# Two phases of a graph network re-ordered: zero-padded operands, the inverse transform a group ahead, s a step ahead of the distances

## The diff under test

Graph phase: TensorE's order was xnT(g+1), forward transform(g), messages' sum(g), s(g+1), messages and conv1(g+1), mask(g+1), distances(g+1). It becomes messages and conv1(g), mask(g), xnT(g+1), distances(g), forward transform(g), s(g+1), messages' sum(g). ScalarE's and VectorE's lists are re-ordered to match, and the bias product takes 128 rows (126 of them zero) in place of 2.

Gates phase: the inverse transform is done a group ahead, between the products of the states and the rank, and its last product takes 128 rows (104 of them zero, zeroed once) in place of 24. VectorE adds x2 and picks the experts ahead of the layer norm's statistics, and takes the sum of the variance and epsilon over from GpSimd. ScalarE copies xn2T at the start of the next step. GpSimd issues one scatter earlier.

Expert phase: TensorE's loop is unrolled 16 times in place of 8.

```diff
-        back_h, back_l, back_rest = table[:, 0:P], table[:, P:2 * P], table[0:3 * LR, 2 * P:3 * P]
+        back_h, back_l, back_rest = [table[:, n * P:(n + 1) * P] for n in range(3)]
-        bias_rows = sb("bias_rows", [2, 2, P], F16)
+        bias_rows = sb("bias_rows", [P, 2, P], F16)
...
+            link(pool.memset(bias_rows[:, :, :], 0.0))
...
+                if u == YREST_FREE:
+                    pool.memset(yrest_both, 0.0).then_inc(yrest_zeroed, 1)
...
# GpSimd, gates
-                scatter(range(1, 2))
+                scatter(range(1, 3))
                 if st.has(-2):
-                    after_apart(pool, ln2_stats, g(-2) + 1)
-                    pool.tensor_scalar(varpb, mvb[p][:, :, 1], EPS, None, ALU.add).then_inc(ln2_var, 1)
                     after_apart(pool, ln2_var, g(-2) + 1)
                     pool.tensor_tensor(rstdb[p], varpb, half[:, :], ALU.pow).then_inc(ln2_power, 1)
-                scatter(range(2, 4))
+                scatter(range(3, 4))
...
# ScalarE, graph: h1(g), xTh(g+1), xT(g+1), kern(g), msg(g), Hh(g), sL/sR(g+1), nmph(g)
                 if st.has(0):
-                    after(act, dist_ps, g(0) + 1)
-                    after(act, A_ready, g(0))
-                    act.activation(kern, bank[3][:, :], ACT.Exp, scale=-1.0).then_inc(kern_ready, 1)
+                    after(act, msg_conv1_ps, g(0) + 1)
+                    after(act, spec_ready, g(0))
+                    act.activation(h1, msg_conv1[:, :, 1, :], ACT.Relu, scale=1.0 / WS).then_inc(h1_ready, 1)
...
# VectorE, graph: xTl(g+1), A(g), xn(g+2), Hl(g), sR(g+1), statistics(g+3), nmpl(g)
+                if st.has(1):
+                    l = st.lane(1, LANES)
+                    after(dve, xT_ready, g(1) + 1)
+                    dve.tensor_tensor(xTl[l], xT[l], xTh[l], ALU.subtract).then_inc(xTl_ready, 1)
                 if st.has(0):
                     after(dve, kern_ready, g(0) + 1)
...
# VectorE, gates: rhn, npre(-1), ysum(0), max, index(-4), x2(-2), negmax, picks(-4), yl(0),
# statistics(-2), counted(-4), varpb(-2), zd(-1), placed, carry(-4), gru(-1), the small ones(-4)
...
# TensorE, graph
+                if st.has(0):
+                    l, p = st.lane(0, LANES), st.side(0)
+                    after(pe, h1_ready, g(0))
+                    after(pe, msg_ready, g(0))
...
+                        pe.matmul(msg_conv1[:, b0:b0 + 2, :, :], ones[:, :], bias_rows[:, :, :].unsqueeze(1).to_broadcast([P, 2, 2, P]), start=True, stop=False)
...
                 if st.has(1):
                     after(pe, xn_ready, g(1) + 1)
...
                 if st.has(0):
+                    after(pe, sLR_ready, g(0) + 1)
+                    after(pe, sR_ready, g(0) + 1)
+                    for b in range(GB):
+                        cols = slice(b * P, (b + 1) * P)
+                        ins = pe.matmul(bank[3][:, cols], sL[0:67, cols], sR[0:67, cols], start=True, stop=True)
+                    ins.then_inc(dist_ps, 1)
...
                         ins = pe.matmul(spec_ps[:, b, :], h1[:, b, :], forward[:, :], start=True, stop=True)
                     ins.then_inc(spec_ready, 1)
+                if st.has(1):
+                    l = st.lane(1, LANES)
+                    after(pe, xTl_ready, g(1) + 1)
+                    after(pe, kern_ready, g(0) + 1)
+                    pe.matmul(bank[3][0:67, :], wseh[:, :], xTh[l], start=True, stop=False)
...
+                if st.has(0):
                     after(pe, msg_ready, g(0) + 1)
                     after(pe, A_ready, g(0) + 1)
                     after(pe, nmpl_ready, g(0))
...
# TensorE, gates: hn(0), logits(-4), products of the states(0), then
+                if st.has(1):
+                    q = st.lane(1, 2)
+                    after(pe, y_landed[q], (st.turn(1, 2) + 1) * 64)
+                    after(pe, ysum_ready, g(1))
+                    for b in range(GB):
...
+                        ins = pe.matmul(o, yrest[q][:, b, :], back_rest, start=False, stop=True)
+                    ins.then_inc(conv2_ps, 1)
                 if st.has(-4):
                     rest(st, 6)
                     after(pe, picks_ready, g(-4) + 1)
...
# TensorE, experts
-            tile_loop(pe, tile_body)
+            tile_loop(pe, tile_body, unrolled=2 * TU)
```

More of the change, by code:

```diff
@@ L237, in build @@
         NW = -(-(NFREQ - 2) // 2)
+        YREST_FREE = 14
         neg = [carve(2 * P).bitcast(F16).rearrange("p (h f o) -> p h f o", h=2, f=2) for _ in range(NWR)]
@@ L246, in build @@
         yg = [carve(W, F16).rearrange("p (b h o) -> p b h o", h=2, o=P) for _ in range(2)]
-        yrest = [carve(W // 2, F16).rearrange("p (b o) -> p b o", o=P) for _ in range(2)]
+        yrest_both = carve(W, F16)
+        yrest = [yrest_both[:, n * W:(n + 1) * W].rearrange("p (b o) -> p b o", o=P) for n in range(2)]
         ysum = carve(W)
@@ L398, in build @@
         fill_landed = sem("fill_landed")
+        yrest_zeroed = sem("yrest_zeroed")
         twice_ready = sem("tile_twice_ready")
@@ L464, in build, with __init__ @@
         class TileStep(Step):
-            def __init__(self, i, par, bounded, which):
-                Step.__init__(self, i, par, bounded, TOPK * NT, TU)
+            def __init__(self, i, par, bounded, which, unrolled=TU):
+                Step.__init__(self, i, par, bounded, TOPK * NT, unrolled)
                 self.which = which
@@ L480, in second, with tile_loop @@
                 return self.which == 1
-        def tile_loop(eng, body, start=0, end=TOPK * NT + 2):
+        def tile_loop(eng, body, start=0, end=TOPK * NT + 2, unrolled=TU):
             def straight(first, last):
@@ L489, in around @@
             def around(first, last, which):
[L490 to L497, removed]
+                with nc.Fori(first // unrolled, last // unrolled, engines=bass.OrderedEngineSet([eng.engine]), hint_back_edge=True) as i:
+                    for u in range(unrolled):
+                        body(TileStep(i, u, False, which, unrolled))
+            across = NT // unrolled * unrolled, -(-(NT + TU // 2) // unrolled) * unrolled
+            ends = TOPK * NT // unrolled * unrolled
+            straight(start, unrolled)
+            around(unrolled, across[0], 0)
             straight(*across)
@@ L922, in states_body @@
                 if st.has(0):
+                    after(act, dist_ps, g(0) + 1)
+                    after(act, A_ready, g(0))
+                    act.activation(kern, bank[3][:, :], ACT.Exp, scale=-1.0).then_inc(kern_ready, 1)
+                    after(act, nmp_ps, g(0))
+                    act.activation(msg, msg_conv1[:, :, 0, :], ACT.Relu).then_inc(msg_ready, 1)
                     after(act, spec_ready, g(0) + 1)
                     act.activation(Hh[:, :, bass.ds(g(0) * GB, GB)], spec_ps.rearrange("p b j -> p j b"), ACT.Copy).then_inc(Hh_ready, 1)
-                    after(act, nmp_ps, g(0) + 1)
-                    act.activation(nmph[st.lane(0, LANES)], bank[5][:, :], ACT.Copy, scale=1.0 / WS).then_inc(nmph_ready, 1)
                 if st.has(1):
@@ L932, in states_body @@
                     act.activation(sR[64:67, :], bank[3][64:67, :], ACT.Square, bias=bse[64:67, 0:1], scale=1.0 / WS).then_inc(sLR_ready, 1)
-                    after(act, msg_conv1_ps, g(1) + 1)
-                    after(act, spec_ready, g(0) + 1)
-                    act.activation(h1, msg_conv1[:, :, 1, :], ACT.Relu, scale=1.0 / WS).then_inc(h1_ready, 1)
+                if st.has(0):
                     after(act, nmp_ps, g(0) + 1)
-                    act.activation(msg, msg_conv1[:, :, 0, :], ACT.Relu).then_inc(msg_ready, 1)
+                    act.activation(nmph[st.lane(0, LANES)], bank[5][:, :], ACT.Copy, scale=1.0 / WS).then_inc(nmph_ready, 1)
             states_loop(act, states_body, -1)
@@ L963, in gates_body @@
                     act.activation(rt, bank[1][:, :], ACT.Tanh, bias=coef[:, BR:BR + 1], scale=0.5 / WS).then_inc(rt_ready, 1)
+                if st.has(-4):
+                    after(act, xn2T_ps, g(-4) + 1)
+                    after(act, logits_ps, g(-5) + 1)
+                    act.activation(xn2T, bank[5][:, :], ACT.Copy).then_inc(xn2T_ready, 1)
+                if st.has(-1):
                     after(act, zd_ready, g(-2) + 1)
@@ L1084, in bias @@
                 bm, bh, bl = bmraw[0:2, :, :], bmh[0:2, :, :], bml[0:2, :, :]
+                dve.wait_ge(s_const, 1)
                 dve.wait_ge(shift_ps, 1)
@@ L1101, in states_body @@
                     dve.tensor_tensor(A, bank[4][:, :], kern, ALU.mult).then_inc(A_ready, 1)
[L1102 to L1111, removed]
                 if st.has(2):
@@ L1120, in states_body @@
                 if st.has(0):
[L1121 to L1124, removed]
+                    after(dve, Hh_ready, g(0) + 1)
+                    some = bass.ds(g(0) * GB, GB)
+                    dve.scalar_tensor_tensor(out=Hl[:, :, some], in0=spec_ps.rearrange("p b j -> p j b"), scalar=1.0,
```

(113 more changed lines are left out.)

40 lines of the change are left out of this document (3 added, 37 removed).

## The computation

```python
xn = layernorm(x)
# graph layer
h = relu(bn(conv1(xn)));  h = bn(conv2(h))        # conv2: 17 taps along the nodes
x_conv = relu(h + xn)
s = xn @ w_se.T + b_se                            # 3 features
dist = sq[:, :, None] + sq[:, None, :] - 2 * s @ s.T
A = exp(-dist) * adj
x_nmp = A @ relu(xn @ w_msg.T + b_msg)
gi = concat(x_conv, x_nmp) @ w_ih.T + b_ih;  gh = xn @ w_hh.T + b_hh
r, z = sigmoid(gi_r + gh_r), sigmoid(gi_z + gh_z)
x = x + (1 - z) * tanh(gi_n + r * gh_n) + z * xn
# routed layer
xn2 = layernorm(x)
gates = top2(softmax(xn2 @ router_w.T)), normalised
x = x + sum over the two experts of gate * (silu(xn2 @ w1.T) * (xn2 @ w3.T)) @ w2.T
```

## The kernel as it stood

| | before |
|---|---|
| runs, median (us) | 1198.1 |
| profiled execution's own time (us) | 1197.21 |
| its span (us) | 1195.4 |
| TensorE busy | 1077.4 us, 90% |
| VectorE busy | 948.1 us, 79% |
| ScalarE busy | 758.4 us, 63% |
| GpSimd busy | 693.6 us, 58% |
| chain that ended last | TensorE 56%, issue 11%, VectorE 11%, DMA 9%, GpSimd 8% |

### Profiler output for the unedited kernel

How to read it: one execution, slowest core, us unless ns; L and a number is a source line. 1 busy time by engine, 2 the same in 40 slices (tenths; PEclk the granted TensorE clock), 3 DMA queues, 4 the chain that set the end, 5 groups by cost and what they waited for, 6 DMA issues and landing times.

```text
span 1195.4 us, 37600 instructions
## 1 busy us (share of the span) xinstructions
PE 1077.4 (90%) x9577; PEld 807.3 (68%) x9578; DVE 948.1 (79%) x3573; ACT 758.4 (63%) x1784; POOL 693.6 (58%) x764
## 2 busy tenths in 40 slices
PE   3999999898999899989989769999999899999994
PEld 2777777663965455555555437888888788888884
DVE  4688888768536788888888757889999789999894
ACT  2888778777436667667767634666666566666662
POOL 4155555401623778888888772565665665666664
PEclk9999999999999999999999978999999999999998
DMA  6966666549676777877885125788887955544551
GB/s 169 238 212 212 211 211 204 194 140 212 179 226 166 176 196 181 198 193 198 204 198 166 50 74 147 191 222 215 211 214 187 196 134 132 130 122 117 130 136 55
DMA packets 288541, 207.56 MB, mean 174 GB/s; under 512 B 149959, under 2 KB 265138, under 8 KB 288466
## 3 DMA queue, kind: packets, MB, share of 16 engines
q1 hardware_dynamic: 270962, 161.52, 53.2%
q0 software_dynamic: 17504, 45.13, 11.9%
HBM read 94.56 MB, written 88.67 MB: 153 GB/s over the span
## 4 chain that ended last, share of the span: by engine, by line
PE 56%; issue 11%; DVE 11%; DMA 9%; POOL 8%; SPq 3%; ACT 2%; DVEq 0%; POOLq 0%; ACTq 0%
PE bank L1673 8%; PE bank L1675 7%; PE bank L1674 7%; DMA routed<-work,spare 6%; PE bank L1688 4%; PE bank L1687 4%; PE bank L1689 4%; POOL routed L849 3%; PE bank L1484 3%; PE bank L1452 2%; DVE spare L1048 2%; PE bank L1471 2%; PE bank L1467 2%; DVE spare L1223 2%; PE bank L1445 2%
## 5 line engine op out<-in xcount | busy, mean ns | idle before, releaser
L1007 ACT ACTIVATE slots<-bank 128x256 f32<-128x256 f32 x426 | 163.3, 383 | 177.1 <-PE bank L1675 169.3
L1673 PE MATMUL bank<-slots,spectral 128*128 128x256 f16 x852 | 233.2, 274 | 11.3 <-issue 7.5
L1675 PE MATMUL bank<-slots,work 128*128 128x256 f16 x852 | 232.2, 273 | 0.0
L1674 PE MATMUL bank<-slots,spectral 128*128 128x256 f16 x852 | 232.2, 273 | 0.0
L1355 DVE SCALAR_TENSOR_TENSOR slots<-bank,slots 128x256 f32<-128x256 f32 x426 | 178.6, 419 | 52.4 <-ACT slots L1007 44.4
L884 POOL DMA_INDIRECT joined<-work,slots x142 | 138.4, 975 | 105.7 <-issue 69.8
L884 POOL DMA_INDIRECT out_dram<-work,slots x142 | 138.2, 973 | 86.9 <-issue 60.7
L1361 DVE TENSOR_TENSOR slots<-slots 128x256 f16<-128x256 f32 x426 | 176.7, 415 | 3.3 <-ACT slots L1012 3.3
L1012 ACT ACTIVATE slots<-slots 128x256 f16<-128x256 f32 x426 | 174.2, 409 | 4.0 <-DVE slots L1355 4.0
L1687 PE MATMUL bank<-spectral,slots 128*128 x852 | 152.1, 219 | 6.7 <-DVE work L1379 5.1
L849 POOL DMA_INDIRECT routed<-work,spare x128 | 134.3, 1049 | 33.1 <-issue 30.3
(11 more groups left out here) (283 smaller groups left out, 2926.4 us busy)
## 6 DMA issues: line engine op xcount, KB each, us to landing
saved_states<-slots SPq DMA_DIRECT2D x32, 768.0 KB, 4.7
slots<-saved_states SPq DMA_DIRECT2D x32, 768.0 KB, 5.8
work<-routed SPq DMA_DIRECT2D x71, 260.0 KB
xring<-in_x_dram SPq DMA_DIRECT2D x64, 256.0 KB, 3.0
work<-joined SPq DMA_DIRECT2D x71, 130.0 KB
conv_spectrum<-xring SPq DMA_DIRECT2D x33, 256.0 KB, 2.3
work<-in_adj_dram SPq DMA_DIRECT2D x32, 256.0 KB, 3.6
work<-conv_spectrum SPq DMA_DIRECT2D x32, 256.0 KB
```

Source lines behind the costliest of these rows:

```text
L1007: act.activation(act1[c], h1_of(st, 0, c), ACT.Silu, scale=1.0 / WS).then_inc(act1_ready, 1)
L1673: pe.matmul(o, hi[:, at], xh, start=True, stop=False)
L1674: pe.matmul(o, hi[:, at], xl, start=False, stop=False)
L1675: ins = pe.matmul(o, lo[:, at], xh, start=False, stop=True)
```

## Measured

Run time went down by 4.5%.

The kernel takes 1143.56 us (median of four runs, 1139.91 to 1149.0) against 1197.59 us before: a ratio of 0.9554, 95% interval 0.9509 to 0.96, so about 54 us are gone. 36 us were predicted.

The account below looks back on a forecast made before the run. TensorE, the engine that works most, was taken as held by a loop through other engines in the gates phase and by its own stream in the graph phase; 1198 less 36 (30, 5 and 1) gives 1162 us, between 1142 and 1184.

Parts of the forecast that it names:

- 5 us for the graph phase: Graph phase: 13 us from the bias product's row change, cut to 5 us because the new order makes s wait.
- The gates phase should give half of what is on offer, 30 us.: Gates phase: 61 us on offer from TensorE's waits and the 24-row product; half taken, as VectorE and GpSimd are busy.
- The 24-row product: Gates phase, inverse transform's last product: 0.2 us lost around it in each of 128 blocks, 26 us, gone with 128 rows.
- In the graph phase TensorE is held by its own stream.: Graph phase: TensorE's own stream of instructions holds it, not a loop through the other engines as in the gates phase.
- The row change of the bias product costs 0.1 us four times a step, 13 us.: Graph phase: the two-row bias product changes the row count four times a step, 0.1 us each over 32 steps, 13 us.
- A graph step takes 6.81 us.: Graph phase: length of one step before the change, read from the profile's rows as 6.81 us.
- The new order makes s and the messages' sum wait, some 8 us.: Graph phase: s waits for exponential and transposed x's low half; slower case: both wait 0.3 us longer, 20 us, slower 0.09.
- The longer unrolling gives 1 us.: Expert phase: the longer unrolling of TensorE's loop was counted as 1 us.

## Looking back

### Why the prediction was right in direction and short by 18 us

The main cause of the 54 us are the re-ordered lists. With the graph phase's old lists put back, and all else as after, the kernel took 1171.95 us instead of 1143.56; in the gates phase the new lists account for 21.6 of 25.2 us, read with the inverse transform back on 24 rows alone. The padded rows complete it: with the new lists, the bias product back on two rows alone made the kernel 1159.36 us.

The predicted 1162 us came from 30 us for the gates phase, 5 us for the graph phase and 1 us for the unrolling. The measured time lies only 1.6 us inside the lower end of the predicted range, 1142 to 1184 us: the width of the range saved it, not the reasoning on the graph phase.

- *The gates phase should give half of what is on offer, 30 us.* Right, at 25.2 us, and for the reason given: VectorE, 83% busy before, is 91% busy after, and of what TensorE still waits for in this phase (28.8 us at four lines) VectorE releases nearly all. The split was off. The 24-row product was to be worth 26 of the 61 us on offer; with it back on 24 rows alone the phase is only 3.6 us longer, the kernel 5 us. Most of what it costs TensorE lay in time in which it would have waited for VectorE anyway.
- *In the graph phase TensorE is held by its own stream.* This is the step that failed. TensorE's own list took 6.72 us, the length of the undisturbed steps in which GpSimd scales no expert weights, but the 22 repeated steps beside GpSimd had a mean of 7.27 us. The other 0.55 us were mostly waits for VectorE, slowed by GpSimd: in two of four steps s came 0.65 us late, behind the subtraction that makes the low half of the transposed x, and in two of four the distances came 0.23 us late, behind -2s. And right behind TensorE's list stood a loop: exponential, two copies of the transposed x, its low half, the spectrum's low half, the normalised x, the low half of the messages' sum, -2s, the distances, and the exponential again. With the old lists, the padded bias and GpSimd held until the subtraction was done, this loop set steps of 6.78 us, with 1.17 us of TensorE in it. Keeping GpSimd away from the rest of that loop too brought them down to 6.60 us. In the new order the distances use the s of the step before, so -2s no longer stands between this step's exponential and the next; TensorE's own list then sets steps of 6.29 to 6.38 us.
- *The row change of the bias product costs 0.1 us four times a step, 13 us.* The price is right, 0.42 us a step, 6.71 against 6.29 us where GpSimd doesn't disturb, but it reaches the end only in the new order. In the old order padding alone changed nothing in the repeated steps: 7.27 us a step with two rows and with 128, and 6.78 us with both when GpSimd is held until the subtraction is done. TensorE saved the 0.42 us there too, and then waited as much longer for -2s. The Trainium skill, in "TensorEngine Tiling (Array Packing)", section "Tiling Modes", says that switching the tiling mode drains TensorE. The trace agrees as far as a price goes, 0.15 to 0.16 us around the 24-row product where 0.05 us is usual; no run shows whether a product of few rows is such a switch.
- *A graph step takes 6.81 us.* It was the shortest of a cycle of four with a mean of 7.27 us. The longer ones held a cost that the prediction didn't see: VectorE's subtraction takes 1.35 us instead of 0.69 where GpSimd's multiplication starts just ahead of it. Holding GpSimd back in the kernel before, with nothing else changed, gave 1185.38 us, ratio 0.9886 (0.9825 to 0.9947), and 10.5 us in the graph phase. In the new order the two still meet, but VectorE comes first, by 0.05 to 0.16 us, and keeps its 0.69 us. Nothing in the change aimed at that, and the margin is narrow: with the bias on two rows GpSimd was ahead again in half of the steps.
- *The new order makes s and the messages' sum wait, some 8 us.* It doesn't: TensorE's idle time in front of s goes from 7.5 to 5.7 us over the whole kernel, and in front of the messages' sum it is 0.5 us. In the repeated steps s came 0.65 us late in two of four and now comes 0.09 us late in two of four.
- *The longer unrolling gives 1 us.* The expert phase is 0.6 us shorter in the profiles; no run tried it alone.

So the term that was mis-sized is the graph phase: 5 us predicted, 28.8 us measured. The repeated steps give 20.8 us of it. Their parts: the new lists alone 7.27 to 6.94 us, the rows on top of them 6.94 to 6.34 us, the rows alone nothing. Of the second, 0.42 us are TensorE's shorter list; the rest is the meeting with GpSimd that the longer step brings back, which was read from the trace and not run apart. Another 6.0 us are a single step behind the loop, in which TensorE of the kernel before stood still for 3.93 us. That step took 10.7 to 12.8 us in every run with the old lists and 6.3 to 6.9 us in the three with the new ones, so the gain goes with the lists; why it does stays open.

### What to carry to other kernels

Before a stall on one engine is given a price, follow the step round from an instruction to its next occurrence: only pieces that lie on that closed loop can pay, and a change that opens the loop can turn a worthless saving into a good one. Look for the loop that comes next as well: here TensorE's list of 6.72 us, VectorE's loop of 6.78 (with GpSimd partly held off) and ScalarE's of 6.57 lay so close that shortening one of them brought up another. Read several steps of a repeated loop before one is taken for its length; here they formed a cycle of four, and one step behind the loop cost 6 us by itself. Where GpSimd works beside VectorE, look whether VectorE's instructions have one length or two, and which of the two engines starts first.

### What the runs showed of the hardware that was not expected

Which of VectorE and GpSimd pays where they meet is settled by hundredths of a microsecond: with VectorE 0.02 us ahead it took 0.69 us and GpSimd 1.36 us, with GpSimd 0.03 us ahead GpSimd took 0.83 us and VectorE 1.35 us. A VectorE that starts later pays less: in the kernel with the bias on two rows the subtraction started 0.27 or 0.35 us behind GpSimd and took 1.10 or 1.02 us, so that it ended 1.37 us after GpSimd had started, as it did when it was 0.02 us behind. VectorE instructions with a single SBUF tensor are hit as well: -2s on 3 x 512 values took 0.41 to 0.48 us elsewhere and 1.08 us when it started 0.07 us behind GpSimd's subtraction.
